# Token means by shifted transfers and GpSimd sums, the gate's row through DRAM, in a vision-transformer block

**Trace summary.** One profiled execution on the slowest core, in us unless ns is written; L12 is line 12 of the kernel. 1 busy time (PEld: TensorE's weight loads), 2 busy tenths in 40 slices (PEclk: granted clock), 3 DMA queues, 4 the chain that ended last, 5 costly groups with the idle time before them and its releaser, 6 DMA issues.

```text
span 98.7 us, 1857 instructions; the slowest of 8 cores (97.3 to 98.7 us)
## 1 busy us (share of the span) xinstructions
PE 92.3 (94%) x654; PEld 78.8 (80%) x656; DVE 62.7 (64%) x167; ACT 53.3 (54%) x115; POOL 62.2 (63%) x78
## 2 busy tenths in 40 slices
PE   6799999999699799999999999999999999999960
PEld 2247855466588478999899999999999999999950
DVE  0326836576944945048988997846589968466351
ACT  6000014389617838069899667676766485647100
POOL 1003001967589956499999999999999999700000
PEclk9999999999999999999999999999999999999999
DMA  2999999991000799999990000000000000000011
GB/s 57 135 240 300 220 318 313 335 283 79 3 7 0 216 259 279 291 257 296 342 402 17 0 0 0 0 7 0 0 0 0 0 0 7 3 0 0 0 63 63
DMA packets 5265, 11.82 MB, mean 120 GB/s; under 512 B 1080, under 2 KB 1800, under 8 KB 5256
## 3 DMA queue, kind: packets, MB, share of 16 engines
q1 hardware_dynamic: 5256, 11.71, 40.7%
HBM read 11.39 MB, written 0.31 MB: 119 GB/s over the span
## 4 chain that ended last, share of the span: by engine, by line
PE 77%; ACT 6%; DVE 6%; DMA 3%; issue 3%; POOL 1%; SPq 0%; DVEq 0%; ACTq 0%
PE ps L394 27%; PE ps L582 25%; PE ps L419 8%; PE ps L453 6%; DMA xl_raw<-xl 3%; PE ps L562 3%; ACT v_masked L676 2%; ACT conv L707 2%; PE ps L400 1%; PE ps L388 1%; POOL q_cube L1058 1%; DVE ps L848 1%; PE ps L406 1%; DVE ps L910 1%; PE ps L513 1%
## 5 line engine op out<-in xcount | busy, mean ns | idle before, releaser
L1016 POOL TENSOR_TENSOR w_lo<-w_raw,w_hi 128x512 fp32r<-128x512 f32 x18 | 24.1, 1340 | 1.4
L740 ACT ACTIVATE g_hi<-ps,b_sb 128x304 fp32r<-128x304 f32 x32 | 16.4, 512 | 12.4 <-DVE ps L910 12.3
L910 DVE TENSOR_TENSOR ps<-ps,r_bc 128x304 f32<-128x304 f32 x32 | 15.1, 477 | 11.4 <-PE ps L582 9.0
L582 PE MATMUL ps<-x_hi,w_hi 128*128 128x304 f32 x64 | 19.7, 308 | 0.1
L394 PE MATMUL ps<-g_hi,w_hi 128*128 128x304 f32 x64 | 19.6, 306 | 0.2 <-DVE g_lo L981 0.2
L582 PE MATMUL ps<-x_lo,w_hi 128*128 128x304 f32 x64 | 19.5, 304 | 0.0
L582 PE MATMUL ps<-x_hi,w_lo 128*128 128x304 f32 x64 | 19.4, 302 | 0.0
L394 PE MATMUL ps<-g_lo,w_hi 128*128 128x304 f32 x64 | 19.3, 302 | 0.0
L394 PE MATMUL ps<-g_hi,w_lo 128*128 128x304 f32 x64 | 19.2, 301 | 0.0
L742 ACT ACTIVATE ps<-ps,b_sb 128x304 f32<-128x304 f32 x32 | 15.6, 488 | 1.0
L981 DVE TENSOR_TENSOR g_lo<-ps,g_hi 128x304 fp32r<-128x304 f32 x32 | 14.8, 464 | 1.0 <-ACT ps L742 1.0
(11 more groups left out here) (127 smaller groups left out, 124.6 us busy)
## 6 DMA issues: line engine op xcount, KB each, us to landing
w_raw<-w_pieces SPq DMA_DIRECT2D x14, 512.0 KB, 11.7
xl_raw<-xl SPq DMA_DIRECT2D x5, 272.0 KB, 5.8
w_att<-w_pieces SPq DMA_DIRECT2D x4, 256.0 KB, 8.2
w_raw<-w_pieces SPq DMA_DIRECT2D x4, 256.0 KB, 8.2
out<-out_sb SPq DMA_DIRECT2D x2, 152.0 KB, 1.8
xl_raw<-xl SPq DMA_DIRECT2D x1, 144.0 KB, 3.3
xl_raw<-xl SPq DMA_DIRECT2D x1, 128.0 KB, 2.8
con_sb<-consts SPq DMA_DIRECT2D x1, 115.0 KB, 8.2
```

The costliest lines, as they stand in the source:

```text
L582: mm = pe.matmul(ps_hid(m), w, x[:, k, :], start=(start and n == parts[0]), stop=(stop and n == parts[-1]))
L740: act.activation(g_hi[:, m % GBUF, :], ps_hid(m), ACT.Gelu, bias=b1_sb[:, m:m + 1]).then_inc(g_hi_ok, 1)
L910: dve.tensor_tensor(ps_hid(m), ps_hid(m), r_bc[:, :], ALU.mult).then_inc(u_ok, 1)
L1016: pool.tensor_tensor(w_lo[:, m, :], w_raw[:, m, :], w_hi[:, m, :].bitcast(F32), ALU.subtract).then_inc(pool_lo, 1)
```

**Starting point.**

| what | value |
|---|---|
| median of 3 runs (lowest, highest) | 99.91 us (99.86, 100.77) |
| profiled execution, its span on the slowest core | 100.48 us, 98.7 us |
| cores | 97.3 to 98.7 us, granted clock 0.993 to 1.000 |
| busy: PE, DVE, ACT, POOL | 94%, 64%, 54%, 63% |
| chain that ended last | PE 77%, ACT 6%, DVE 6%, DMA 3% |
| mean: product L617, copy L731 | from 41.37 us, 0.67 us; from 42.08 us, 0.51 us |
| L1096, m_sb added to h2 on POOL, x2 | from 84.03 us, 1.64 us |
| last product of TensorE | from 95.12 us, 0.30 us |
| last sum of VectorE | from 96.03 us, 0.47 us |

**Reference program.**

```python
h = concat([cls_tok, patch_embed(x)])            # 64 images x 38 tokens x 256
h = h + attention(layernorm(h))                  # 16 heads, then the projection
# the block below is where the change acts
u = layernorm(h)
logits = rms_norm(u @ gate_w.T + gate_b) * rms_w # 8 experts
g = max(softmax(logits / 0.5))                   # one number per token
norm_g = g / (g + 1e-6)                          # the "gate's row"
y = sum over experts of (gelu(u @ w1 + b1) @ w2 + b2)
out = h + y * norm_g                             # h with its mean over the 256 features
```

**Change tried.** m_part goes by six transfers into three copies shifted by 32, 64 and 96 partitions; GpSimd adds them to it, which leaves the sum of the four groups on every partition. The scale of 8 and the product with 1/256 fall away together, the bias's mean goes into a table early (fixed_all). The gate's row is written by three transfers of four-byte pieces to a DRAM row and read back by one transfer to all 128 partitions. The products and ScalarE copies that did both are gone.

```diff
@@ SyncE, behind all the loads
+            sp.wait_ge(m_part_ok, 1)
+            for d in range(3):
+                shift = MEAN_COLS * (d + 1)
+                sp.dma_start(m_rot[0:128 - shift, d, :], m_part[shift:128, :]).then_inc(m_rot_ok, 16)
+                sp.dma_start(m_rot[128 - shift:128, d, :], m_part[0:shift, :]).then_inc(m_rot_ok, 16)
+
+            sp.wait_ge(gate_v, NT + GATE_STEPS)
+            for t in range(NT):
+                sp.dma_start(n_row[own_cols(t)].unsqueeze(1),
+                             gate_n[SKIP[t] * SEQ:TT, t:t + 1]).then_inc(n_row_ok, 16)
+            sp.wait_ge(n_row_ok, 16 * NT)
+            sp.dma_start(row_bc[:, :], n_row.unsqueeze(0).to_broadcast([128, TOK])).then_inc(n_ok, 16)
@@ TensorE
             hidden(3)
-            pe.wait_ge(m_part_ok, 1)
-            pe.matmul(ps_m, mean_w[:, :], m_part[:, :], start=True, stop=True).then_inc(m_ps, 1)
             pe.wait_ge(r2_ok, 1)
             broadcast(ps_r, r2, r_ps)
...
-            pe.wait_ge(m_ok, 1)
+            pe.wait_ge(m_part_ok, 1)
             hidden(5)
...
             back(MT - HBUF, 1).then_inc(y_part, 1)
-            pe.wait_ge(gate_v, NT + GATE_STEPS)
-            broadcast(ps_n, gate_n, n_ps)
             late = [(m, k) for k in range(KT) for m in range(MT - HBUF + 1, MT)]
@@ ScalarE
             act.activation(fixed_mean[:, :], ps_fixed, ACT.Copy).then_inc(fixed_mean_ok, 1)
+            act.wait_ge(fixed_mean_ok, 1)
+            act.activation(fixed_all[:, :], fixed_mean[:, 0:SEQ], ACT.Identity,
+                           bias=fixed_mean[:, SEQ:SEQ + 1]).then_inc(fixed_all_ok, 1)
...
-            act.activation(m_part[:, :], ps_m, ACT.Copy, scale=float(D // MEAN_COLS)).then_inc(m_part_ok, 1)
+            act.activation(m_part[:, :], ps_m, ACT.Copy).then_inc(m_part_ok, 1)
             split_hi(PAIR[0])
-            act.wait_ge(m_ps, 1)
-            act.activation(m_sb[:, :], ps_m, ACT.Identity, bias=fixed_mean[:, SEQ:SEQ + 1]).then_inc(m_ok, 1)
...
-            act.wait_ge(n_ps, 1)
-            act.activation(row_bc[:, :], ps_n, ACT.Copy).then_inc(n_ok, 1)
@@ VectorE
-            dve.wait_ge(n_ok, 1)
+            dve.wait_ge(n_ok, 16)
@@ GpSimd, after its last split of the weights
+            pool.wait_ge(fixed_all_ok, 1)
...
-                                   fixed_mean[:, 0:SEQ].unsqueeze(1).to_broadcast([128, IMG, SEQ]),
+                                   fixed_all[:, :].unsqueeze(1).to_broadcast([128, IMG, SEQ]),
...
-            pool.wait_ge(m_ok, 1)
+            pool.wait_ge(m_rot_ok, 6 * 16)
+            for d in range(3):
+                if d > 0:
+                    pool.wait_ge(m_sum_ok, d)
+                pool.tensor_tensor(m_sum[:, :], (m_part if d == 0 else m_sum)[:, :], m_rot[:, d, :],
+                                   ALU.add).then_inc(m_sum_ok, 1)
+            pool.wait_ge(m_sum_ok, 3)
             for k in range(KT):
                 pool.wait_ge(h_fixed_ok, k + 1)
-                pool.tensor_tensor(h2[:, k, :], h2[:, k, :], m_sb[:, :], ALU.add).then_inc(h2_ok, 1)
+                pool.tensor_tensor(h2[:, k, :], h2[:, k, :], m_sum[:, :], ALU.add).then_inc(h2_ok, 1)
```

More of the change, by code:

```diff
@@ L136, in vit_block @@
         fixed_mean = sb("fixed_mean", [128, SEQ + 1])
+        fixed_all = sb("fixed_all", [128, SEQ])
         lin_sum = sb("lin_sum", [128, PKT])
@@ L157, in vit_block @@
         m_part = sb("m_part", [128, TOK])
-        m_sb = sb("m_sb", [128, TOK])
+        m_rot = sb("m_rot", [128, 3, TOK])
+        m_sum = sb("m_sum", [128, TOK])
+        n_row = nc.dram_tensor("n_row", (TOK,), F32, kind="Internal").ap()
         row_bc = sb("row_bc", [128, TOK])
@@ L202, in vit_block @@
         ps_logit = ps[0:TT, PROJ_BANKS[1], 0:NT * EXPERTS].rearrange("p (t n) -> p t n", t=NT)
-        N_BANK = HID_BANKS[MT % HBUF]
-        ps_n = ps[:, N_BANK, 0:TOK]
         by_image = lambda ap: ap.rearrange("p (i s) -> p i s", i=IMG)
@@ L238, in vit_block @@
         fixed_mean_ok = sem("fixed_mean_ok")
+        fixed_all_ok = sem("fixed_all_ok")
         patch_ps = sem("patch_ps")
@@ L283, in vit_block @@
         m_part_ok = sem("m_part_ok")
-        m_ps = sem("m_ps")
-        m_ok = sem("m_ok")
+        m_rot_ok = sem("m_rot_ok")
+        m_sum_ok = sem("m_sum_ok")
         x2_hi = sem("x2_hi")
@@ L302, in vit_block @@
         gate_t = sem("gate_t")
-        n_ps = sem("n_ps")
+        n_row_ok = sem("n_row_ok")
         n_ok = sem("n_ok")
```

**Estimate beforehand.** TensorE was taken to bound the kernel and end 0.6 to 0.8 us earlier, near 94.7; output ending at 95.7 instead of 96.5, less late four-byte landings, left 0.55 us gain: 99.35 us, range 98.8 to 100.4.

**Effect.** The edit cost 19.5% of the run time.

The change makes the kernel slower: 120.46 us is the median of four runs, where the kernel before had 100.32 beside it. The ratio is 1.195, with a 95% interval of 1.184 to 1.206. Some runs were disturbed, with cores at a lower granted clock than in the others: here the one of 127.91 us, which is left out of the ratio, and further down those of 102.05 and 101.92 us. The other three runs of the changed kernel took 119.25 to 120.56 us.

What follows compares the result with a forecast made beforehand.

Steps and rivals of the forecast that it cites:

- an issue takes 0.35 us and a transfer lands 1.8 us after it: Three transfers of the gate's row after gate_n at 89.24: the last was to land near 91.8 us.
- four-byte pieces may land later: Gate's row to DRAM: later landing than estimated eats part of the 0.8 us, so the gain was taken as 0.55.
- strongest way to the other side: Gate's row: if each DRAM trip takes 2.7 us or more, row at 95.4, time 100.9; slower by over 1% had 0.16.
- The spread back: Gate's row read back from DRAM: another 1.8 us, ending near 93.6, where VectorE began its first half at 93.49.
- The removal of the second product for the means: TensorE at L617, issued at 41.37 us: frees next to nothing, as the product behind waits for GpSimd's r until 41.72.
- The gate's spread in front of the last products: TensorE before the last products: takes 91.01 - 90.42 = 0.59 us of a full engine, which the change removes.
- GpSimd's sums: Three sums of some 0.8 us run in GpSimd's free time: done at 85.67, h2 wanted only after 92.
- The six transfers: Shifted transfers for the means: run in GpSimd's free time along with its sums, before h2 is wanted after 92.
- The gain of up to 0.18 us through ScalarE's freed copy: Losing the mean's 0.51 us copy starts first hidden blocks about 0.3 us sooner; TensorE waited only 0.18 us at 47.49.

**Why the prediction was wrong.**

The forecast was 99.35 us, a gain of 0.55, and the kernel takes 120.46: it is slower by 19.5%.

**The main cause is how the 304 gate numbers are written to DRAM: four bytes each, side by side in 1,216 bytes.** They land 11 to 19 us after the first issue, depending on the core. Only then can the row be read back and the output be formed. With the same 304 writes put 64 bytes apart, and a row written early read back in place of theirs, they landed after 2.1 to 2.2 us on every core and the kernel took 102.27 us; 1,024 bytes apart it took 101.92 and 102.09. With as many bytes of another tile written in three whole pieces it took 101.72, with the pieces side by side in SBUF 102.60. The writes stayed slow when the row that is read back was the one written early and only the first 114 pieces went side by side (6.4 to 12.5 us), so it is not the reading that makes them slow.

**The step that failed: "an issue takes 0.35 us and a transfer lands 1.8 us after it".** The issue was right: three took 1.03 us. The landing was taken from a store of the output, whose 128 pieces are 1,216 bytes each, and was used for pieces of four bytes. For the third of these the chain of waits has 18.26 us. The prediction said that four-byte pieces may land later, but priced that at 0.25 us of the gain. Its "strongest way to the other side" named the right transfers, with 2.7 us for each trip; the first took 18.26 us and the second 6.08.

The Trainium skill, "DMA: Bandwidth & Descriptors", section Specifications, says that a DMA engine reads, modifies and writes again whatever is below 512 bytes. The runs agree only in part: pieces of four bytes landed in 2.1 us when they stood 64 bytes apart, so their smallness alone does not cost 17 us. That several such changes of the same few bytes have to follow one another would fit the runs at 4, 64 and 1,024 bytes; no run shows it happening.

**Which rivals fell.** A fixed price for a DRAM row written and read in the kernel: the whole-piece store landed in 1.9 us. Four-byte pieces slow in the DMA engines themselves: to SBUF they landed in 3.4 us, 2.23 of them issues, and in the changed kernel the DMA engines moved all 320 packets in the first 2.5 us after 88 us and nothing more until the spread back was issued at 107.14 us. A loss by the means' part: with the gate's products back and the means as changed the kernel took 100.55 us against 100.62, ratio 0.9984 (0.9956 to 1.0013). A slower TensorE: its clock was 1.00 up to 88.2 us and fell only when it had nothing left to do.

**The second transfer was mis-sized too.** The spread back was put at 1.8 us. It took 6.1 us on the slowest core and up to 13.1 on another. That is not the price of the spread alone: behind writes that did not collide it took 2.8 to 3.9 us (whole pieces) and about 3.2 to 4.6 us (64 bytes apart). In the changed kernel core 4 could issue it at 98.87 us and got it at 112.0, while its neighbour, core 5, issued at 106.62 and got it at 112.7. So it also waited, and for what stays open. The neighbour's small writes alone don't explain it: with only 114 pieces side by side and another row, written early, read back, cores 0, 2 and 5 had it after 2.9 us while the neighbour's small writes were still out. What differs there is that the row read was not the one just written in small pieces. The Trainium skill, "HBM Reference", section Specifications (TRN2), has one memory domain for each pair of cores. The traces fit in that the two cores of a pair got their rows within 0.7 us of each other in the changed kernel, though no run isolates it.

**What was right.** The removal of the second product for the means freed nothing, as forecast: TensorE now waits 0.26 us in its place for r, which GpSimd computes and the hidden blocks need. The gate's spread in front of the last products was put at 0.59 us, and TensorE's way from gate_n to its last product shortened from 6.18 to 5.51 us, by 0.67, and by as much on every core. GpSimd's sums ended at 87.41 us and were never waited for. The six transfers for them did not land in 1.8 us either but 12.9 to 13.7 us after their issues, as the DMA engines were busy with the weights until some 53 us; nobody wanted them before 83 us. The gain of up to 0.18 us through ScalarE's freed copy did not come: r_bc starts 1.02 us after r is ready in both kernels (42.74 - 41.72 and 41.77 - 40.75), since it waits for the product and not for the copy, and the wait of 0.18 us is still there. From r to gate_n the kernel is 0.13 us quicker all the same (47.39 instead of 47.52), with the gate's products put back as well; it builds up along the pipeline, and no run shows from what.

**Where the 0.67 us went.** VectorE needs the row before it can use it, and the estimate had it 4.4 us after gate_n (93.6 - 89.24). From gate_n to the end of VectorE's last sum the kernel before takes 7.3 us on every core. With the pieces 64 bytes apart VectorE could begin 5.5 us (core 1) to 7.0 us (core 3) after gate_n, and the last sum ended 7.5 to 9.0 us after it: even without the collision, four-byte pieces through DRAM lose 0.2 to 1.7 us against the products. With three whole pieces it could begin after 4.6 us (core 6) to 5.9, and the last sum ended after 6.6 to 7.9 us, 7.1 in the mean: a little sooner than before on five of the eight cores, with the whole gain, 6.6 instead of 7.3, on core 6 alone. The times of the whole kernels, 102.27 and 101.72 us against 100.61 and 100.62, can't be compared that finely: they are single runs, and with whole pieces the slowest core had r ready only at 43.50 us, where the kernel before has it at 40.3 to 41.7 us.

**What to carry to other kernels.**

Don't write a column of single numbers from many partitions side by side into DRAM on a path that something waits for: here 304 four-byte pieces took 11 to 19 us where the same pieces 64 bytes apart took 2.2. Price a transfer by a row with the same size of piece and the same target, not by the bytes or by another transfer's landing; where no such row exists, the range has to say so. And work out how soon a transfer has to be back before handing it the last step of a chain: the products cost TensorE 0.67 us, and that was won in full only where the row was back 4.6 us after gate_n, on one core of one run. Last, compare such variants from a common event in the trace (here gate_n to the last sum) and not by single times of the kernel, of which one held 3 us of lateness from ahead of the change.

**What the runs showed of the hardware.**

- 304 four-byte writes side by side in DRAM are counted as landed 11.0 to 19.0 us after the first issue; 64 or 1,024 bytes apart 2.1 to 2.4 us; as three whole pieces 1.9 us; side by side in one partition of SBUF 3.4 to 3.5 us.
- Issuing the three four-byte transfers took 1.0 to 1.2 us towards DRAM and 2.2 us towards SBUF.
- One 1,216-byte DRAM row spread to 128 partitions landed in 2.9 to 3.2 us when the neighbour core was not doing the same (cores 0 to 5 of the run with 114 pieces), and in 5.0 us on core 7, where core 6 issued its own within 0.3 us. A store of the same 152 KB took 1.8 us. Core 7:

```profile
98.69 0.35 SPq L394 DMA_DIRECT2D row_bc<-n_read  x1
...
DMA to landing us min/median/max: 5.0/5.0/5.0
```
